# A transformer block in eight copies: expert weights get five ring slots and two single-use homes inside memory that the attention stage gives up

## What was changed

The tensors of the trunk are placed again, grouped by when they are last used. Four ring slots (20 to 23) now lie over tensors of the trunk, and so do two homes that hold pieces 0 and 1 of the experts and are not filled again. The working tensors of the expert stage move to other places. Seven loads (five slots, two homes) are issued in the trunk behind waits on `parts_ready`, `turned_mm`, `pv_mm` and `y_mm`; the expert stage begins with piece 26, which waits for three products. The load of the gating weights moves into the trunk. The fillers ahead of the transposes are 6 in place of 18. The one-hot matrices that scatter the results are built at the third pair, transposed behind the `up` product of the fourth and copied out by ScalarE behind that, where before all this stood ahead of or behind the first pair. The zeroing of `gated` and `hT` is moved behind the first products and behind the gather.

```diff
-OWN, AFTER_FIRST, AFTER_VALUES, AFTER_FFN, AFTER_SECOND, AT_TOP = range(0, 7), range(7, 10), range(10, 15), range(15, 20), range(20, 22), range(22, 24)
+OWN, AFTER_FIRST, AFTER_VALUES, AFTER_FFN = range(0, 7), range(7, 10), range(10, 15), range(15, 20)
...
-MOE_SLOTS = [6, 0, 1, *AFTER_FIRST, 4, 3, *AFTER_FFN, *AFTER_VALUES, 5, 2, *AFTER_SECOND, *AT_TOP]
-NSLOT, TRUNK_PIECES = len(MOE_SLOTS), 19
+MOE_SLOTS = [6, 0, 1, *AFTER_FIRST, 4, 3, *AFTER_FFN, *AFTER_VALUES, 5, 20, 21, 22, 23, 2]
+NSLOT, TRUNK_SLOTS, ONCE = len(MOE_SLOTS), 19, 2
...
-                        S.load_expert_piece(sp, k)
+                        S.load_expert_piece(sp, k + ONCE)
...
+                sp.dma_start(S.gwT[:].rearrange("p c e -> p (c e)"), A["gate_w"]).then_inc(S.gw_in, 16)
...
-                expert_pieces(18, TRUNK_PIECES)
+                expert_pieces(18, TRUNK_SLOTS)
+
+                sp.wait_ge(T1.parts_ready, 2)
+                expert_pieces(19, 20, own_slots=False)
+                sp.wait_ge(T1.turned_mm, DC * ROUNDS)
+                S.load_expert_piece(sp, 0)
+                expert_pieces(20, 21, own_slots=False)
+                sp.wait_ge(T1.pv_mm, DC * ROUNDS)
+                S.load_expert_piece(sp, 1)
+                expert_pieces(21, 22, own_slots=False)
+                sp.wait_ge(T1.y_mm, 1)
+                sp.wait_ge(Q.bias_added, 2)
+                expert_pieces(22, NSLOT, own_slots=False)
...
-        HT = 2 * DOWN_LAG
-
-
-        values = S.VT1[:].rearrange("p j d -> p (j d)")
-        xs, xT = values[:, 0:D], values[:, D:D + DC * NQ].rearrange("p (c q) -> p c q", c=DC)
-        keys = S.KT1[:].rearrange("p c k -> p (c k)")
-        parts = keys[:, 0:4 * BANK].rearrange("p (n b) -> p n b", n=4)
-        y_parts = values[:, 0:2 * D].rearrange("p (n d) -> p n d", n=2)
-        xe = values[:, 2 * D:4 * D].rearrange("p (c e s) -> p c e s", c=DC, e=NE)
-        upto, work, maskT = parts[:, 3, 0:NQ], parts[0:NE, 3, NQ:2 * NQ], parts[0:NE, 3, 2 * NQ:3 * NQ]
-        gated = values[:, 4 * D:4 * D + NE * 4 * ST].rearrange("p (e a s) -> p e a s", e=NE, a=4)
-        hT = sb("hT", [P, HT, 4, ST])
-        gwT = sb("gwT", [P, DC, NE])
+        HT, SCATTER_AT = 2 * DOWN_LAG, 3
+
+        parts = S.once[0].rearrange("p (n b) -> p n b", n=4)
+        y_parts = S.once[1][:, 0:2 * D].rearrange("p (n d) -> p n d", n=2)
+        gated = S.once[1][:, 2 * D:2 * D + NE * 4 * ST].rearrange("p (e a s) -> p e a s", e=NE, a=4)
+        xe = S.xe[:].rearrange("p (c e s) -> p c e s", c=DC, e=NE)
+        xs = S.xs[:]
+        hT = S.xs[:].rearrange("p (n t s) -> p n t s", n=HT, t=4)
+        scatter = S.scatter[:].rearrange("p (e q) -> p e q", e=NE)
+        xT = S.scatter[:, 0:DC * NQ].rearrange("p (c q) -> p c q", c=DC)
+        upto, work, maskT = S.scatter[:, 4 * NQ:5 * NQ], S.scatter[0:NE, 5 * NQ:6 * NQ], S.scatter[0:NE, 6 * NQ:7 * NQ]
+        gwT, gw_in = S.gwT, S.gw_in
...
-                sp.dma_start(gwT[:].rearrange("p c e -> p (c e)"), A["gate_w"]).then_inc(gw_in, 16)
-                for n in range(TRUNK_PIECES, NSLOT):
-                    S.load_expert_piece(sp, n)
-                for n in range(NSLOT, NPIECES - 1):
+                for n in range(NSLOT + ONCE, NPIECES - 1):
                     sp.wait_ge(w_used, n - NSLOT + 1)
...
-                nc.gpsimd.memset(gated, 0.0).then_inc(zeros_done, 1)
                 nc.gpsimd.memset(xe[:, :, :, CAP:ST], 0.0).then_inc(zeros_done, 1)
-                nc.gpsimd.memset(hT[:, :, :, CAP:ST], 0.0).then_inc(zeros_done, 1)
-
                 nc.gpsimd.tensor_tensor(both[:], S.ident[:, 0:ST], S.ident[:, ST:2 * ST], ALU.add).then_inc(pool_own, 1)
                 for k in range(2, 4):
                     pool.wait_ge(pool_own, k + 2)
                     nc.gpsimd.tensor_tensor(both[:], both[:], S.ident[:, k * ST:(k + 1) * ST], ALU.add).then_inc(pool_own, 1)
 
+                pool.wait_ge(gather_mm, 2)
+                nc.gpsimd.memset(hT[:, :, :, CAP:ST], 0.0).then_inc(zeros_done, 1)
+
+                pool.wait_ge(w_used, 2)
+                nc.gpsimd.memset(gated, 0.0).then_inc(zeros_done, 1)
+
             @block.tensor
             def _(pe):
 
-                keep_busy(nc, S, ob, 18)
+                keep_busy(nc, S, ob, 6)
...
-                        last = nc.tensor.transpose(fb[:, e // 4, (e % 4) * NQ:(e % 4 + 1) * NQ], gated[0:NQ, e].rearrange("q a s -> q (a s)"), S.ident[0:NQ, 0:NQ])
+                        last = nc.tensor.transpose((ob, rb)[e // 4][:, (e % 4) * NQ:(e % 4 + 1) * NQ], gated[0:NQ, e].rearrange("q a s -> q (a s)"), S.ident[0:NQ, 0:NQ])
...
+                    if n == AT["down", 0]:
+                        pe.wait_ge(zeros_done, 2)
+                    if k == 0 and e == 1:
+                        pe.wait_ge(scat_out, 2)
...
-                pe.wait_ge(zeros_done, 3)
+                pe.wait_ge(zeros_done, 1)
...
-                        if (matrix, p) == ("up", 0):
+                        if (matrix, p) == ("up", SCATTER_AT):
...
-                                pe.wait_ge(scat_out, 1)
...
-                act.wait_ge(scat_mm, 1)
-                nc.scalar.copy(scatter.rearrange("s (h e) q -> s h (e q)", h=2), fb[:, :, 0:4 * NQ]).then_inc(scat_out, 1)
+
+                def scattered_out():
+                    act.wait_ge(scat_mm, 1)
+                    for half, bank in enumerate((ob, rb)):
+                        nc.scalar.copy(scatter.rearrange("s (h e) q -> s h (e q)", h=2)[:, half, :], bank[:, 0:4 * NQ]).then_inc(scat_out, 1)
...
+                    if (matrix, p) == ("gate", SCATTER_AT + 1):
+                        scattered_out()
...
-                dve.wait_ge(hot_ready, 1)
-                dve.wait_ge(zeros_done, 3)
-                for k in range(4):
-                    last = nc.vector.tensor_tensor(gated[0:NQ, :, k, 0:CAP], hot[0:NQ], aff[0:NQ, :].unsqueeze(2).broadcast_to([NQ, NE, CAP]), ALU.mult)
-                last.then_inc(gated_ready, 1)
+
+                def choice():
+                    dve.wait_ge(hot_ready, 1)
+                    dve.wait_ge(zeros_done, 3)
+                    for k in range(4):
+                        last = nc.vector.tensor_tensor(gated[0:NQ, :, k, 0:CAP], hot[0:NQ], aff[0:NQ, :].unsqueeze(2).broadcast_to([NQ, NE, CAP]), ALU.mult)
+                    last.then_inc(gated_ready, 1)
...
+                        if p == SCATTER_AT - 1:
+                            choice()
...
+        scratch, slot = sb.at, 4 * PIECE
+        late_values = (4 * NK + KC * D) * 4
+        of_slot_20 = Place(nc, scratch, scratch + slot)
+        of_slot_21_and_once = Place(nc, scratch + slot, scratch + 3 * slot)
+        of_slot_22_and_once = Place(nc, scratch + 3 * slot, scratch + 3 * slot + late_values)
+        of_slot_23 = Place(nc, of_slot_22_and_once.end, of_slot_22_and_once.end + slot)
+        sb.at = of_slot_23.end
+        S.QM, S.top_high = of_slot_20("QM", [P, DC, 2, NQ]), of_slot_20("top_high", [P, DC, NQ], F32R)
+        S.tops, S.w1_all, S.bias_rows = of_slot_20("tops", [P, DC, HPC, DH]), of_slot_20("w1_all", [P, DM, 3]), of_slot_20("bias_rows", [2 * DC, P])
+        S.KT1, S.QMs = of_slot_21_and_once("KT1", [P, DC, NK]), of_slot_21_and_once("QMs", [P, DC, 2, NQ])
+        S.top_parts = of_slot_21_and_once("top_parts", [P, DC, NQ], F32R)
+        work, S.VT1 = of_slot_22_and_once("work", [P, 4 * NK]), of_slot_22_and_once("V1", [P, KC, D])
         S.junk = work.rearrange("p (n k) -> p n k", n=4)
         S.ET = work[:, 0:2 * HPC * CHUNKS * NQ].rearrange("p (n g t q) -> p n g t q", n=2, g=HPC, t=CHUNKS)
-        assert scratch + 2 * 4 * PIECE <= sb.at
-        late_ring = Place(nc, scratch, sb.at)
-        last_slots = [late_ring(f"ring{20 + n}", [P, PIECE]) for n in range(2)]
-        S.ring = [r[:] for r in own + laid_over + last_slots]
-
-        late = late_ring.at
-        S.tops, S.ones_r = sb("tops", [P, DC, HPC, DH]), sb("ones_r", [P, P], F32R)
-        S.xn, S.xnT, S.rden = sb("xn", [P, D]), sb("xnT", [P, DC, NQ]), sb("rden", [P, NQ])
+        late_ring = Place(nc, scratch, of_slot_22_and_once.end)
+        slot_20, slot_21, once_0, slot_22, once_1 = (late_ring(n, [P, PIECE]) for n in ("ring20", "ring21", "once0", "ring22", "once1"))
+        S.xe, S.xs = late_ring("xe", [P, NE * DC * ST]), late_ring("xs", [P, D])
+        S.late = late_ring
+        slot_23 = Place(nc, of_slot_22_and_once.end, of_slot_23.end)("ring23", [P, PIECE])
+        S.ring = [r[:] for r in [*own, *laid_over, slot_20, slot_21, slot_22, slot_23]]
...
+            if n < ONCE:
+                return S.once_in[n], 16
+            slot = MOE_SLOTS[(n - ONCE) % NSLOT]
+            return S.ring_in[slot], 16 * (TRUNK_TURNS[slot] + (n - ONCE) // NSLOT + 1)
```

More of the change, by code:

```diff
@@ L1092, in mixture_stage @@
         mask, rank, slot = sb("mask", [P, NE]), sb("rank", [P, NE]), sb("slot", [P, CAP])
-        hot = sb("hot", [P, NE, CAP])
-        scatter = keys[:, 4 * BANK:4 * BANK + NE * NQ].rearrange("p (e q) -> p e q", e=NE)
```

(37 more changed lines are left out.)

## The program it belongs to

```python
x = x + tanh(g_xattn[0]) * xattn0(layernorm(x), ctx)     # 16 heads of 32
x = x + tanh(g_ffn[0])   * ternary_ffn(layernorm(x))     # 512 -> 2048 -> 512
x = x + tanh(g_xattn[1]) * xattn1(layernorm(x), ctx, ctx) # softmax twice: the first gives a temperature per head
x = x + tanh(g_ffn[1])   * experts(layernorm(x))

def experts(x, gate_w, w_gate, w_up, w_down):   # E = 8, inner 2048
    affinity = softmax(x @ gate_w.T).T          # (8, 100)
    gating, idx = top_k(affinity, 24)           # each expert chooses 24 rows
    x_in = x[idx]
    h = silu(x_in @ w_gate) * (x_in @ w_up)
    return zeros.at[idx].add(gating * (h @ w_down))
```

## The kernel as it stood

| | before |
|---|---|
| median of 3 runs | 451.94 us (451.05 to 463.44) |
| the profiled execution, its time | 450.06 us |
| its span, slowest core | 448.2 us (cores 443.7 to 448.2) |
| TensorE busy | 340.4 us (76%) |
| VectorE busy | 179.6 us (40%) |
| ScalarE busy | 135.2 us (30%) |
| moved by DMA | 124.69 MB, mean 278 GB/s |
| share of the chain that ended last | DMA 44%, TensorE 9% |

### Profiler output for the unedited kernel

How to read it: one execution, slowest core, us unless ns; L and a number is a source line. 1 busy time by engine, 2 the same in 40 slices (tenths; PEclk the granted TensorE clock), 3 DMA queues, 4 the chain that set the end, 5 groups by cost and what they waited for, 6 DMA issues and landing times.

```text
span 448.2 us, 7684 instructions; the slowest of 8 cores (443.7 to 448.2 us)
## 1 busy us (share of the span) xinstructions
PE 340.4 (76%) x3266; PEld 183.0 (41%) x3266; DVE 179.6 (40%) x325; ACT 135.2 (30%) x218; POOL 7.9 (2%) x30
## 2 busy tenths in 40 slices
PE   2999989989987987978999466466656657556665
PEld 2997667876655556745333111111111111111121
DVE  2536897677849941235544211212111121111221
ACT  3556656796747843422111000000000000000000
POOL 2000000010010000020000000000000000000000
PEclk9989999999997588999999965955866765785686
DMA  7998454557999269129999999999999999999992
GB/s 186 289 343 292 134 192 149 194 203 259 303 336 334 96 204 322 44 72 322 330 330 342 337 344 351 336 341 336 334 330 349 335 345 341 341 330 344 344 331 80
DMA packets 20475, 124.69 MB, mean 278 GB/s; under 512 B 3110, under 2 KB 4470, under 8 KB 5850
## 3 DMA queue, kind: packets, MB, share of 16 engines
q1 hardware_dynamic: 20442, 124.20, 82.3%
HBM read 123.99 MB, written 0.20 MB: 277 GB/s over the span
## 4 chain that ended last, share of the span: by engine, by line
DMA 44%; PE 9%; DVE 1%; issue 0%; ACT 0%
DMA ring<-in_moe_down 22%; DMA ring<-in_moe_up 15%; DMA ring<-in_moe_gate 8%; PE moe_gu L1192 4%; PE moe_ob L135 1%; PE moe_yb L1192 1%; PE moe_fb L1215 1%; PE moe_rb L1192 1%; PE moe_fb L1275 0%; PE moe_rb L1242 0%; PE moe_gu L1242 0%; PE moe_gu L1176 0%; PE moe_ob L1251 0%; DVE KT L1337 0%; PE moe_yb L1161 0%
## 5 line engine op out<-in xcount | busy, mean ns | idle before, releaser
L1192 PE MATMUL moe_gu<-ring,V 128*32 128x512 f32 x512 | 88.7, 773 | 41.3 <-DMA ring<-in_moe_gate 24.1
L1359 DVE STREAM_TRANSPOSE KT<-moe_gu 128x512 f32<-128x512 f32 x32 | 22.9, 717 | 118.3 <-PE moe_gu L1192 118.3
L1300 ACT ACTIVATE sg<-moe_fb 128x96 f32<-128x96 f32 x32 | 8.0, 250 | 178.6 <-PE moe_fb L1215 178.6
L1192 PEld LDWEIGHTS moe_gu<-ring,V 128*32 128x32 f32 x512 | 14.1, 122 | 80.4 <-issue 63.2
L1365 DVE STREAM_TRANSPOSE KT<-moe_gu 128x512 f32<-128x512 f32 x32 | 22.9, 717 | 50.7 <-PE moe_gu L1192 50.6
L503 PE MATMUL trunk_big<-w,ctxT 128*128 128x512 f32 (+1 forms) x144 | 40.0, 426 | 0.1
L1192 PE MATMUL moe_yb<-ring,hT 128*32 128x512 f32 x128 | 22.0, 762 | 18.9 <-DMA ring<-in_moe_down 18.9
L503 PEld LDWEIGHTS trunk_big<-w,ctxT 128*128 128x128 f32 (+1 forms) x144 | 26.7, 193 | 11.1 <-issue 4.5
L1215 PEld LDWEIGHTS moe_fb<-KT,both 128*32 128x32 f32 x512 | 18.0, 136 | 27.3 <-issue 25.6
L1192 PE MATMUL moe_rb<-ring,hT 128*32 128x512 f32 x96 | 17.4, 801 | 12.4 <-DMA ring<-in_moe_down 12.4
L260 ACT ACTIVATE work<-trunk_big 128x1200 f32<-128x1200 f32 x16 | 18.7, 1171 | 26.0 <-PE trunk_big L252 26.0
(11 more groups left out here) (207 smaller groups left out, 430.6 us busy)
## 6 DMA issues: line engine op xcount, KB each, us to landing
ring<-in_moe_gate SPq DMA_DIRECT2D x32, 1024.0 KB, 32.4
ring<-in_moe_up SPq DMA_DIRECT2D x32, 1024.0 KB, 32.7
ring<-in_moe_down SPq DMA_DIRECT2D x31, 1024.0 KB, 33.0
ring<-in_ffn SPq DMA_DIRECT2D x12, 1024.0 KB, 8.1
ring<-in_kv SPq DMA_DIRECT2D x3, 1024.0 KB, 13.4
ring<-in_wq SPq DMA_DIRECT2D x2, 1024.0 KB, 11.7
ring<-in_wo SPq DMA_DIRECT2D x2, 1024.0 KB, 13.1
ring<-in_ctx SPq DMA_DIRECT2D x4, 361.0 KB, 8.2
```

What stands on the lines that cost most here:

```text
L1192: last = nc.tensor.matmul(bank[t * ST:(t + 1) * ST, :], operand(t), w[:, t * BANK:(t + 1) * BANK], start=start, stop=stop)
L1359: nc.vector.transpose(parts[:, 2 * (p % 2), :], gu[:, 2 * p % 3, :]).then_inc(gate_out, 1)
```

## Forecast, written ahead of the run

The DMA queue was taken to bound the kernel from the expert stage to the end: 21.6 us saved less 14.3 us later start is 7.3 us off 451.9, so 444.6 us, range 441 to 449.5.

## Measured

Faster: a run takes 1.3% less time than it did.

The changed kernel takes 445.23 us (median of 4 runs, 444.75 to 445.48) beside 451.5 us of the kernel before on the same chip: a ratio of 0.987, 95% interval 0.984 to 0.990. On a second chip it was 442.81 us beside 448.17 us, ratio 0.988 (0.985 to 0.991). It is faster by 1.2 to 1.3%, clear of noise and less than 2%. Medians are of all runs, while ratios leave out slow ones, in which the cores of one die showed a lower clock; without its slow run of 463.44 us the kernel before has 451.05 us here, and the gain is 5.8 us.

A forecast was written before the change was run, and what follows sets the result against it.

The forecast's parts named there:

- both terms of the sum: Final load stream: 21.6 us taken off by fewer pieces, 14.3 us given back by its later start.
- The main cause: Empty DMA queue ahead of the expert stage: seven pieces put there cut the final stream from 77 pieces to 70.
- DMA sets the end: Expert stage to the end: the DMA queue sets the time, always busy at 339 GB/s at 300 to 400 us.
- Seven pieces at 3.09 us, 21.6 us: Final unbroken stream: seven fewer pieces of 1.049 MB, 3.09 us each, take away 21.6 us.
- The stream begins 14.3 us later: Start of the final stream: piece 26 waits for the third product, so 211.4 us instead of 197.06 us.
- 1.9 us for the fewer fillers: Ahead of the transposes: they start after the normalisation at 198.9 us, not 200.9 us, about 1.9 us earlier.
- The scatter work moved back: third product 0.9 us behind the second: First expert products: without scatter work behind the first pair, the third release follows the second's 212.43 us at 213.3 us.
- The six late loads landed by about 209 us: Gap before the first product: six late loads landed by about 189.1 + 1.5 + 6 x 3.09 = 209 us.
- The 1.5 us from an issue to its data: Late loads in the gap: 1.5 us added after the last scores end at 189.1 us, before six transfers.
- The early loads might hold the trunk up: Last attention or gating: loads or moved memory delay the first product some 9 us, giving 454 us; no separate chance given.

The follow-up runs named there:

- the first execution: First profiled execution of the changed kernel, against the kernel before: mean span over the eight cores 439.8 us beside 445.7 us.
- the second execution: Profiled execution of the same changed kernel on the second chip: mean span 438.5 us, beside 445.7 us of the kernel before on the first chip.

## Review

### Why the prediction was nearly right in the whole and off in two terms

The prediction took 7.3 us off, with 444.6 us as the likeliest time. Measured were 6.3 us (451.5 to 445.2 us), 5.8 us by the ratio of 0.987, and 5.4 us on a second chip. On the mean of the cores both terms of the sum were larger than forecast: 22.8 us in place of 21.6 us taken off, 17.0 us in place of 14.3 us given back. Part of the second miss was hidden by the first, which was luck. The likeliest time came within 0.6 us of the measured one also because the kernel before took 451.5 us and not 451.9 us.

**The main cause.** The gain is the seven expert pieces that cross in a stretch where the DMA queue used to lie empty, less the time by which the final stream of loads now begins later. In the gap only 3 GB/s were moved at 185 to 190 us before; now six of the loads cross from 190 to 210 us at shares of 0.91 to 1.01. With the seven loads alone put back to the start of the expert stage, and everything else of the change left in, the kernel took 448.4 us beside 449.3 us of the kernel before (ratio 0.998, against 0.987 and 0.988 of the whole change).

**DMA sets the end.** Right, also by the profile, whose chain that ended last runs through DMA for 45% of the span and through TensorE for 9%. From the first refill of a used slot to the end of a core the changed kernel took 228.2 and 228.3 us in two executions, whatever the gating did, and the stretch at 300 to 400 us still moves 340 GB/s. The Trainium skill, page "DMA: Bandwidth & Descriptors", section "Bandwidth", gives each of two streaming cores of one memory domain about 358 GB/s; this trace agrees in kind, with 339 and 340 GB/s, all eight cores running.

**Seven pieces at 3.09 us, 21.6 us.** Slightly too small. The last stretch shrank by 22.8 us on the mean of the cores. Against the kernel with the seven loads put back, which streams 77 pieces without a hole, it is 22.0 us, or 3.14 us a piece. The other 0.8 us was a hole that the prediction did not see: in the kernel before five loads did not always reach to the first product, and on one core the queue had a share of only 0.29 for 2 us. That this hole makes up the 0.8 us is argued from the rows, not tested.

**The stream begins 14.3 us later.** This is the step that missed. It began 17.0 us later in the first execution and 15.6 us later in the second. Of the 17.0 us, 1.5 us is a later start of the expert stage, which the second execution did not repeat (194.5 us, against 194.3 us before). The lasting part, 1.1 us, is how long the stage takes to its first product. The prediction read that from one core, the slowest, which had kept the full clock: 13.7 us, less 1.9 us for the fewer fillers, makes 11.8 us. But four of the eight cores of the kernel before had their first product only at 15.1 to 15.3 us, and the mean was 14.5 us. Core 4 of the kernel before, first filler and first product:

```profile
192.64 5.96 PE L135 MATMUL moe_ob<-ones 128*128 128x512 f32 x18 [2.38 <-PEq L89]
...
207.98 1.92 PE L1192 MATMUL moe_gu<-ring,V 128*32 128x512 f32 x16 [0.69 <-issue]
```

The saving itself came nearly as forecast, 1.5 to 1.6 us on the mean of the cores (14.5 to 13.0 and 12.9 us). The fewer fillers did let the transposes start right after the normalisation, 2.2 to 2.7 us into the stage in place of 4.2 to 5.8 us. So 0.8 us of the 1.1 us is the start from a full-clock core, and 0.3 us a smaller saving, since on part of the cores TensorE again ran at half clock behind the transposes. The slowest core after, timeline:

```profile
195.82 2.15 PE L135 MATMUL moe_ob<-ones 128*128 128x512 f32 x6 [2.54 <-PEq L89]
...
197.99 0.93 PE L1166 MATMUL moe_rb<-ident,xs 100*128 100x100 f32 x4
...
202.77 4.19 PE L135 MATMUL moe_ob<-ones 128*128 128x512 f32 x9
...
205.30 0.20 DVE L1357 TENSOR_SCALAR scatter<-scatter 8x100 f32<-8x100 f32 x1
...
206.89 0.22 PE L1179 MATMUL moe_yb<-ident,scatter 8*100 8x8 f32 x1
...
210.63 1.92 PE L1203 MATMUL moe_gu<-once,xe 128*32 128x512 f32 x16 [0.70 <-issue]
```

A core of the same execution that kept the full clock:

```profile
193.94 1.62 PE L135 MATMUL moe_ob<-ones 128*128 128x512 f32 x6 [2.38 <-PEq L89]
...
196.11 0.56 PE L1166 MATMUL moe_rb<-ident,xs 100*128 100x100 f32 x4 [0.55 <-DVE xs L159]
...
199.27 2.33 PE L135 MATMUL moe_ob<-ones 128*128 128x512 f32 x9
...
205.70 1.88 PE L1203 MATMUL moe_gu<-once,xe 128*32 128x512 f32 x13 [0.70 <-issue]
```

The full-clock core has its first product 11.8 us into the stage, which is the 13.7 us of before less the predicted 1.9 us. The slowest core needs 14.8 us: nine fillers take 4.19 us in place of 2.33 us, and the mask that is ready at 205.50 us is transposed only at 206.89 us, behind them. What the engine had done before its clock fell on the slowest core: it was busy 2.73 us of the window 190 to 195 us and stood still for 2.5 us ahead of the six fillers. The full-clock core had stood still for 2.4 us at the same place, so these rows do not tell which core falls, and that stays open. The Trainium skill, page "TensorE: Matmul & The Clock Gate", section "What's actually happening", says that "the default state is throttled, and activity releases the throttle". The trace agrees with it: 0.50 at 200 to 205 us, behind that idle time; TensorE was then busy without a break, and the clock was 0.81 over 205 to 210 us and 1.00 at 210 to 215 us.

**The scatter work moved back: third product 0.9 us behind the second.** Right. Without the two homes, where the refills wait for products 1, 2 and 3, they went out at 206.19, 207.05 and 207.91 us, 0.86 us apart; before the change the third had come 1.84 us behind the second (214.27 and 212.43 us). In the changed kernel piece 26, the first refill, went out 2.8 us behind the start of the first product (213.46 and 210.63 us on the slowest core). No run put the scatter work back alone, so what it is worth in the time is not measured.

**The six late loads landed by about 209 us.** Nearly right: on the slowest core the queue moved 418 GB/s at 209 to 210 us and 49 GB/s at 210 to 211 us, so the last of them landed shortly after 210 us. The 1.5 us from an issue to its data in that sum stands in no row; there the issue was at 188.13 us and data flowed from about 190.5 us (share 0.49 at 190 to 191 us), some 2.4 us.

**The early loads might hold the trunk up.** They did not: with six or eighteen fillers the expert stage started at 194.5 us on the mean of the cores, against 194.3 us before.

**What the fillers were worth.** Put back to 18 in the changed kernel they cost 2.1 us (444.89 against 442.81 us on one chip). With the loads put back the same six fillers brought the first product 2 us forward and the time stayed within 1 us of the kernel before. The gating was off the path as long as the queue had loads to issue at the stage's start, and came onto it through this change, since the queue now stands empty until the third product. So the seven loads are the cause without which nothing is gained, and 2.1 us of their gain need the shorter gating as well.

### What to carry to other kernels

Where a transfer queue sets the end, price a prefetch as pieces moved into idle time less the delay of the first refill. Here the first five early pieces did little more than pay for that delay (15.5 us against 14.0 us). Each of the two homes was worth its transfer less the one product by which it puts the first refill off (3.09 - 0.9 us): together some 4 us, where the five early slots by themselves brought 1.0 us, not clear of noise. After such a change look again at what gates the first refill: small work that cost nothing before now counts one to one, and fillers ahead of it are to be placed where TensorE would wait anyway.

### What was not expected of the hardware

Fillers on the path cut both ways. Twelve fewer ahead of the transposes gained 2.1 us in the time, though three of eight cores of the first execution then had their first product at 14.2 us or later (11.8 us at full clock). Four fewer in the top-24 step, with nothing waiting behind them on cores at full clock, cost those cores 1.3 us: the granted clock fell to 0.51 and the gather went from 1.57 to 2.91 us. On two cores of that execution the first product took 3.64 us in place of 1.9 us at a clock of 0.50. Which cores fall to half clock changes from one execution to the next; with the same code the first product came anywhere from 11.7 to 14.8 us into the stage.
